# Attention with a routed feed-forward block: the last chunk's normed tiles on another engine, and the order of the tail

### What does this kernel compute?

```python
x = layernorm(x + softmax(causal(Q @ K.T * scale)) @ V)
scores = softmax(x @ gate_w.T)
idx = top_k(scores + gate_bias, 2)
y = sum over e of gate_e * ((silu(x @ w1[e].T) * (x @ w3[e].T)) @ w2[e].T)
z = (silu(x @ sw1.T) * (x @ sw3.T)) @ sw2.T        # two shared experts of width 128
out = layernorm(x + y + z)                         # mean and variance over 128, eps 1e-5
```

### What does the change do?

- Tiles 8 to 11 are finished by ACT, o = rstd2 * y2 + bias in one operation a tile, with bias = -mean * rstd2, which DVE makes in one small operation (`norm2_scaled_mean`). DVE applies tiles 12 to 15 only, in two parts of two tiles.
- The stores of tiles 0 to 3 and 4 to 7 are issued by SyncE, that of tiles 8 to 11 by ACT.
- The last `down` (chunk 2) runs its 16 products by step: all four tiles with the first h, then all four with the second, and it waits for each h by itself.
- DVE's list of calls for the tail has another order: `h_step(21)` directly behind `h_step(20)`, the Newton operations between the statistics of the chunks, the routed adds of tiles 14 and 15 behind the factor.
- The warm-up tile is 128x128 in place of 128x512; the eight warm-up products read it four times over.

```diff
--- before.py
+++ after.py
@@ -96,11 +96,11 @@
 
     FACTORS = [(8, 12), (12, 14), (14, 16)]
     ACT_FACTORS = [(0, 8)]
-    PARTS = [(8, 12), (12, 14), (14, 15), (15, 16)]
-    ACT_PARTS = [(0, 4), (4, 8)]
+    PARTS = [(12, 14), (14, 16)]
+    ACT_PARTS = [(0, 4), (4, 8), (8, 12)]
     ACT_CENTRED = [(0, 4), (4, 8)]
     STATS = [(0, 4), (4, 8), (12, 14), (8, 12), (14, 16)]
-    MEANS = [(t0, t1) for t0, t1 in STATS if any(a <= t0 and t1 <= b for a, b in ACT_PARTS)]
+    MEANS = [(t0, t1) for t0, t1 in STATS if any(a <= t0 and t1 <= b for a, b in ACT_CENTRED)]
     VARS = [part for part in STATS if part not in MEANS]
 
     def upto_last(calls, part):
@@ -234,7 +234,7 @@
         y_out = sb("y_out", [P, YRING, CT, D])
         y_back = sb("y_back", [P, NCH, CT, TOPK, D])
         zeros = y_back[:, :, :, :, :].rearrange("p f t k d -> p (f t k d)")[:, 0:REGION // ZEROS]
-        warm = sb("warm", [P, C], bf16)
+        warm = sb("warm", [P, P], bf16)
         act_dummy = sb("act_dummy", [P, 5])
         less_mean = sb("less_mean", [P, NT])
         y2 = y1
@@ -280,6 +280,7 @@
         half_sd2_ready, rstd2_by_dve = sem("half_sd2_ready"), sem("rstd2_by_dve")
         rstd2_ready, o_ready, stored = sem("rstd2_ready"), sem("o_ready"), sem("stored")
         centred_ready, o_by_act = sem("centred_ready"), sem("o_by_act")
+        less_mean_scaled = sem("less_mean_scaled")
 
         block = ctx.enter_context(nc.Block())
 
@@ -331,16 +332,22 @@
                 sp.dma_start(out.rearrange("b (t p) d -> p (b t) d", p=P)[:, t0:t1, :], o[:, t0:t1, :]
                              ).then_inc(stored, 16)
 
+            def store_scaled(k):
+                sp.wait_ge(o_by_act, k + 1)
+                t0, t1 = ACT_PARTS[k]
+                sp.dma_start(out.rearrange("b (t p) d -> p (b t) d", p=P)[:, t0:t1, :], o[:, t0:t1, :]
+                             ).then_inc(stored, 16)
+
             for u in range(NU):
                 sp.wait_ge(scattered[u], 16 * CT * len(UNITS[u]) * TOPK)
                 for k in range(RG[u]):
                     if k == FG:
                         sp.wait_ge(rows_ready, u + 1)
                     load_x(RG0[u] + k)
+            store_scaled(0)
+            store_scaled(1)
             store(0)
             store(1)
-            store(2)
-            store(3)
             sp.wait_ge(stored, 16 * (len(PARTS) + len(ACT_PARTS)))
 
         @block.gpsimd
@@ -571,6 +578,14 @@
                 act.wait_ge(rstd2_by_dve, upto_last(ACT_FACTORS, ACT_PARTS[k]))
                 for g in range(t0, t1):
                     last = nc.scalar.activation(o[:, g, :], y2[:, g, :], ACT.Identity, scale=rstd2[:, g:g + 1])
+                last.then_inc(o_by_act, 1)
+
+            def finished(k):
+                t0, t1 = ACT_PARTS[k]
+                act.wait_ge(less_mean_scaled, 1)
+                for g in range(t0, t1):
+                    last = nc.scalar.activation(o[:, g, :], y2[:, g, :], ACT.Identity, bias=less_mean[:, g:g + 1],
+                                                scale=rstd2[:, g:g + 1])
                 last.then_inc(o_by_act, 1)
 
             def store_scaled(k):
@@ -709,9 +724,9 @@
             half_sd2_tiles(0)
             centred(1)
             scaled(0)
-            store_scaled(0)
             scaled(1)
-            store_scaled(1)
+            finished(2)
+            store_scaled(2)
 
         @block.vector
         def _(dve):
@@ -1129,6 +1144,14 @@
                 after(("mean2", k))
                 nc.vector.tensor_scalar(less_mean[:, g0:g1], mv2[:, g0:g1, 0], -1.0, None, ALU.mult
                                         ).then_inc(mean2_ready, 1)
+
+            def norm2_scaled_mean(k):
+
+                g0, g1 = ACT_PARTS[k]
+                after(("mean2", STATS.index(ACT_PARTS[k])))
+                dve.wait_ge(rstd2_ready, upto_last(FACTORS, ACT_PARTS[k]))
+                nc.vector.scalar_tensor_tensor(less_mean[:, g0:g1], mv2[:, g0:g1, 0], -1.0, rstd2[:, g0:g1],
+                                               ALU.mult, ALU.mult).then_inc(less_mean_scaled, 1)
 
             def norm2_var(k):
                 g0, g1 = STATS[k]
@@ -1467,34 +1490,33 @@
             norm2_less_mean(0)
             shared_sum(1, to=True)
             h_step(20)
+            h_step(21)
             routed_first(3, 0, 2, to=True)
-            h_step(21)
             norm2_stats(1, last="shared")
+            norm2_mean(1)
+            norm2_less_mean(1)
             routed_second(3, 0, 2)
+            shared_sum(2, to=True)
+            newton2_inverse(0)
+            norm2_stats(3, last="shared")
+            newton2_ratio(0)
+            norm2_stats(2)
+            norm2_mean(3)
+            newton2_root(0)
+            norm2_var(3)
+            norm2_mean(2)
+            newton2_factor(0)
+            norm2_var(2)
             routed_first(3, 2, 3, to=True)
-            norm2_mean(1)
-            shared_sum(2, to=True)
-            norm2_stats(2)
-            norm2_less_mean(1)
-            norm2_stats(3, last="shared")
             routed_first(3, 3, 4, to=True)
-            norm2_mean(3)
-            newton2_inverse(0)
-            norm2_mean(2)
-            newton2_ratio(0)
-            norm2_var(3)
-            norm2_var(2)
-            newton2_root(0)
+            routed_second(3, 2, 3)
             routed_second(3, 3, 4)
-            routed_second(3, 2, 3)
-            newton2_factor(0)
             norm2_stats(4)
+            norm2_scaled_mean(2)
             norm2_mean(4)
             norm2_var(4)
             norm2_apply(0)
             norm2_apply(1)
-            norm2_apply(2)
-            norm2_apply(3)
 
         @block.tensor
         def _(pe):
@@ -1647,7 +1669,9 @@
 
             def down(j):
                 kind, n, s = STEPS[j]
-                pe.wait_ge(h_ready, 1 + (j if kind == "r" else max(STEP_OF["s", n, k] for k in range(SH))))
+                by_step = (kind, n) == Z_USES[-1]
+                if not by_step:
+                    pe.wait_ge(h_ready, 1 + (j if kind == "r" else max(STEP_OF["s", n, k] for k in range(SH))))
                 use = Z[kind, n]
                 if use:
                     pe.wait_ge(z_free, use)
@@ -1655,10 +1679,14 @@
                     pe.wait_ge(y1_ready, NT)
                 if kind == "s":
                     pe.wait_ge(ld_ws[2], 16)
-                    for t in range(CT):
-                        for k in range(SH):
-                            last = mm(ps_z[:, P * t:P * (t + 1)], h[:, h_place(STEP_OF["s", n, k]), P * t:P * (t + 1)],
-                                      ws[2][:, P * k:P * (k + 1)], start=k == 0, stop=k == SH - 1)
+
+                    for k, t in ([(k, t) for k in range(SH) for t in range(CT)] if by_step else
+                                 [(k, t) for t in range(CT) for k in range(SH)]):
+                        if by_step and t == 0:
+                            pe.wait_ge(h_ready, 1 + STEP_OF["s", n, k])
+                        last = mm(ps_z[:, P * t:P * (t + 1)], h[:, h_place(STEP_OF["s", n, k]), P * t:P * (t + 1)],
+                                  ws[2][:, P * k:P * (k + 1)], start=k == 0 and not (by_step and t),
+                                  stop=k == SH - 1 and not (by_step and t < CT - 1))
                 else:
                     for t in range(tiles_of(n)):
                         last = mm(ps_z[:, P * t:P * (t + 1)], h[:, h_place(j), P * t:P * (t + 1)],
@@ -1667,7 +1695,7 @@
 
             pe.wait_ge(warm_ready, 1)
             for _ in range(WARM):
-                mm(ps_m[:, :], warm[:, 0:P], warm[:, :], start=True, stop=True)
+                mm(ps_m[:, :], warm[:, :], warm[:, :].unsqueeze(1).to_broadcast([P, CT, P]), start=True, stop=True)
             pe.wait_ge(ld_watt, 16)
             pe.wait_ge(ld_xT[0], 16)
             project(0, 0, ps_s[:, 0, 0:C]).then_inc(kq_made, 1)
```

### What does the profiler show before the change?

The page is one execution under the profiler, slowest core; times in us unless marked ns, Lnnn a source line. Parts: engine busy times, 40 slices in busy tenths (PEclk is TensorE's granted clock), DMA queues, the critical chain, the costliest instruction groups (busy, mean ns, idle before and its releaser), DMA issues.

```text
span 143.6 us, 2913 instructions
## 1 busy us (share of the span) xinstructions
PE 128.6 (90%) x860; PEld 101.8 (71%) x860; DVE 96.8 (67%) x435; ACT 70.2 (49%) x147; POOL 78.8 (55%) x110
## 2 busy tenths in 40 slices
PE   6999999999999999899999999989999999996000
PEld 2366666898767767879998997979999956565000
DVE  5035748668867997499579785782178574699970
ACT  3147346472366537573974435225464352217460
POOL 6400009302377887723776177577777787777440
PEclk9999999999999999999999999999999999999955
DMA  3499999999811111126443476658564385211145
GB/s 96 128 288 322 292 405 433 408 429 415 364 48 51 45 55 37 62 67 189 140 133 114 142 216 181 201 135 248 167 185 112 88 222 130 57 45 50 37 127 167
DMA packets 26256, 25.24 MB, mean 176 GB/s; under 512 B 2304, under 2 KB 23808, under 8 KB 25216
## 3 DMA queue, kind: packets, MB, share of 16 engines
q1 hardware_dynamic: 15696, 16.59, 34.7%
q0 software_dynamic: 2048, 4.20, 10.4%
q10 hardware_dynamic: 8496, 4.27, 10.1%
HBM read 9.91 MB, written 15.14 MB: 174 GB/s over the span
## 4 chain that ended last, share of the span: by engine, by line
PE 63%; DVE 9%; POOL 7%; issue 5%; SPq 4%; DMA 3%; ACT 3%; DVEq 2%; ACTq 0%; POOLq 0%
PE ps_z L1573 11%; PE ps_s L1641 11%; PE ps_s L1535 10%; POOL y_back L405 7%; PE ps_z L1664 7%; PE ps_t L1550 5%; PE ps_m L1506 3%; SPq L326 3%; PE ps_m L1670 3%; PE ps_s L1634 2%; PE ps_t L1611 2%; PE ps_s L1506 2%; PE ps_m L1510 2%; PE ps_m L1587 2%; ACT xs L573 2%
## 5 line engine op out<-in xcount | busy, mean ns | idle before, releaser
L394 POOL DMA_INDIRECT xs_scratch<-x,slots x32 | 31.6, 986 | 12.6 <-issue 9.1
L405 POOL DMA_INDIRECT y_back<-ys_scratch,rows_y x32 | 30.6, 955 | 11.1 <-issue 10.5
L369 POOL TENSOR_TENSOR rstd<-ve,minus_half 128x1 f32<-128x1 f32 (+1 forms) x13 | 7.9, 612 | 32.2 <-DVE ve L776 32.1
L1037 DVE TENSOR_TENSOR h<-silu,ps_s 128x512 f32<-128x512 f32 (+1 forms) x22 | 14.6, 664 | 12.2 <-PE ps_s L1641 5.8
L536 ACT ACTIVATE silu<-ps_s 128x512 f32<-128x512 f32 (+1 forms) x22 | 12.8, 584 | 16.3 <-PE ps_s L1634 9.6
L1573 PEld LDWEIGHTS ps_z<-v,pT 128*128 128x128 f32 x144 | 17.5, 192 | 3.5 <-issue 2.3
L1573 PE MATMUL ps_z<-v,pT 128*128 128x128 f32 x144 | 19.4, 280 | 0.2 <-issue 0.2
L1535 PE MATMUL ps_s<-kT,qT 128*128 128x512 f32 (+3 forms) x48 | 18.2, 492 | 0.0
L730 DVE TENSOR_REDUCE negmax<-ps_s 128x1 f32<-128x128 f32 (+7 forms) x16 | 12.0, 751 | 8.0 <-PE ps_s L1537 8.0
L502 ACT ACTIVATE probs<-ps_s,negmax 128x128 f32<-128x128 f32 (+7 forms) x16 | 11.9, 742 | 7.3 <-DVE negmax L730 7.0
L543 ACT COPY y_out<-ps_z 128x512 f32<-128x512 f32 (+1 forms) x14 | 7.9, 564 | 14.7 <-PE ps_z L1664 14.4
(11 more groups left out here) (145 smaller groups left out, 226.0 us busy)
## 6 DMA issues: line engine op xcount, KB each, us to landing
xs_scratch<-y_back SPq DMA_DIRECT2D x2, 4160.0 KB, 20.1
ys_scratch<-y_out ACTq DMA_DIRECT2D x11, 256.0 KB, 3.1
x_in<-xs_scratch SPq DMA_DIRECT2D x29, 64.0 KB
x_in<-xs_scratch SPq DMA_DIRECT2D x6, 256.0 KB, 3.3
xs<-in_x_dram SPq DMA_DIRECT2D x2, 512.0 KB, 6.7
ys_scratch<-y_out ACTq DMA_DIRECT2D x3, 192.0 KB, 2.4
xT<-in_xT_dram SPq DMA_DIRECT2D x2, 256.0 KB, 3.9
xT<-in_xT_dram SPq DMA_DIRECT2D x1, 512.0 KB, 6.8
```

The costliest lines, as they stand in the source:

```text
L394: nc.gpsimd.indirect_dma_start(xs_dram[f // 2], bass.IndirectOffsetOnAxis(slots[:, f, k, t:t + 1], 0), x1[:, CT * f + t, :], None).then_in ...
L405: nc.gpsimd.indirect_dma_start(y_back[:, f, t, k, :], None, ys_dram[u], bass.IndirectOffsetOnAxis(rows_y[:, k, f, t:t + 1], 0)).then_inc(g ...
L1037: nc.vector.tensor_tensor(h[:, h_place(j), 0:w], silu[:, j % 2, 0:w], ps_s[:, j % 2, C:C + w], ALU.mult).then_inc(h_ready, 1)
```

### What were the times without the change?

| what | value |
|---|---|
| time, median of 3 runs | 144.71 us (144.17 to 145.08) |
| the profiled execution: its own time | 145.37 us |
| the profiled execution: span in the profile | 143.6 us |
| busy: PE, DVE, ACT, POOL | 128.6, 96.8, 70.2, 78.8 us |
| POOL's last gather issue (3, 3, second) | 132.59 us, for 0.95 us |
| last weight product of the run (`down(20)`) ends | 132.48 us |
| ACT multiplies tiles 0 to 3, then 4 to 7 | from 136.23 us, from 138.02 us |
| DVE applies tiles 8 to 15 | 136.94 to 139.08 us |

### What was predicted before the run?

The prediction took a relay of DVE, ACT and 1 MB of output stores to bound the end. It counted 0.7 us from the stores and at most 0.1 us from the warm-up, and forecast 143.9 us (143.0 to 144.9).

### What happened to the run time?

New time over old: 1.0046, so close to no change.

| | before | after |
|---|---|---|
| time, median of 16 runs | 145.00 us (144.17 to 145.69) | 145.57 us (144.99 to 146.34) |
| ratio, after to before | | 1.0046, 95% interval 1.0025 to 1.0067 |
| the profiled execution: its own time, its span | 145.37 us, 143.6 us | 145.37 us, 143.5 us |

The change made the kernel 0.5% slower, and the time lies outside the range that was given. So the traces are compared from a common point near the end, not from the start of the span: the start of DVE's shared sum of chunk 1.

A forecast was written before the change was run, and what follows sets the result against it.

The forecast's parts named there:

- The step that failed first: Output stores at the kernel's end: first bytes flow 1 us sooner, last end at about 141.2 instead of 141.9 us: 0.7 us.
- The term that set the time: DVE's tail: statistics of the last two tiles come 0.4 us later, so its last tiles end near 138.9 us, before 139.08.
- two others: DVE's tail: two adds of routed outputs said to move in front of the factor for tiles 0 to 7, four behind.
- The last products: Chunk 2's matrix products: wait 0.84 us for the last h; half need only the h before, so end about 0.9 us sooner.
- The factor for tiles 0 to 7: DVE's norm factor near the end: reached 0.9 us sooner, so ACT starts its tiles at about 135.3 instead of 136.23 us.
- ACT's twelve tiles: ACT's normed tiles at the end: twelve at 0.32 us take it to about 139.2 us, when its last store leaves.
- 0.1 us at most: Start of the kernel: the smaller warm-up tile shortens one short fill, counted as 0.1 us at most.

### Why was the prediction wrong?

**The main cause.** The time of this kernel ends with POOL, not with the stores. In each of the eight traces POOL's closing drain ends 5.3 us behind POOL's last operation. Before the change that was at 143.4 us, while SyncE was through with the stores at 142.8. The change gave DVE another order of work, in which the variance of tiles 14 and 15, which POOL's last power waits for, comes later. Counted from the shared sum of chunk 1, this power ends 0.50 us later in the changed kernel (10.68 instead of 10.18 us), and the kernel became 0.67 us slower (ratio 1.0046). The order alone, put into the kernel before, cost 1.3 us (ratio 1.0088); the changed kernel with the old order stood at the time of before (0.9998). Three powers more on POOL that nothing reads, each 0.7 us, cost about 2 us beside the changed kernel (2.2 by the medians), with no store waiting for them.

**The step that failed first** said that the bytes of the stores flow sooner, the last end at about 141.2 instead of 141.9 us, and the kernel gains these 0.7 us. The bytes did end sooner, at 140.9 us. But the step took all of the 1.7 us between the last byte and the end of the span as a tail of the stores. Only 0.9 us of it is that (SyncE is through 0.9 us behind the last byte in both traces); the other 0.8 us was a wait for POOL, and the change stretched it to 1.7 us. The chain that the profile prints did not show it: over busy work alone, it ended with ACT's last tile in the kernel before. The Trainium skill, in "VectorE: DVE Perf Modes", section "The DRAIN you can't avoid", describes drains of about 12 ns on all five engines that the runtime places before and after a program. SyncE's of 13 ns is as short; POOL's of 6073 ns is not. These drains belong to a line of the kernel, so they need not be the ones that the page means.

**The term that set the time was seen and put aside.** The prediction said that the statistics of the last two tiles come 0.4 us later, and then asked only when DVE's last tiles end. From the shared sum of chunk 1 the last variance ends 9.88 us later instead of 9.12: 0.76, nearly twice the 0.4. Of this, 0.26 us is hidden, because before, POOL was still at the power in front when the variance came. The other 0.50 us reach the end through the drain. The direction does not rest on one pair of traces: the last variance ends 9.00 to 9.18 us behind that point in the four traces with the old order, and 9.86 to 10.15 us in the four with the new one.

**Why the order costs more than its sum of operations.** The prediction moved durations: four routed adds behind the factor 1/sd of tiles 0 to 7, "two others" in front of it. In the diff no others move in front. The rows show that the place counts too: put into the kernel before, the new order makes the same 45 operations of DVE take 10.15 us instead of 9.12. A wait of 0.49 us for ACT's silu, which two adds used to fill, is new, and one of 0.29 us for the products is gone; the rest of the 1.03 us is spread over neighbours that need each other's result, read from the rows and not tested one by one. The same section of the Trainium skill has the semaphore between chained operations cost nothing extra, for eight equal copies. Here the order differs and not only the semaphores, and the traces do not separate the two.

**What was right, and what was sized too large.** The last products lost their 0.84 us wait for the second h, as forecast. The factor for tiles 0 to 7 was to come 0.9 us sooner; ACT began at 135.00 instead of 136.23 us, which is 0.6 us sooner counted from the shared sum (7.69 instead of 8.32 us). ACT's twelve tiles ran without a break, but from the same point its last store left 0.3 us later (11.70 instead of 11.42 us). SyncE was through with the stores 14.49 us behind the shared sum instead of 14.89: 0.4 us where the forecast had 0.7. With POOL's powers left out of both kernels, so that the drain sets neither end, they took 144.19 us (before) and 144.25 us (changed), and no gain could be measured on the stores' side.

**The warm-up tile** alone gave a ratio of 1.0008 (0.9980 to 1.0035): nothing that can be seen, as forecast (0.1 us at most).

**What stays open.** The order alone cost 1.3 us (0.84 to 1.7) where its one trace has 0.77 us, counted from the shared sum of chunk 1, and the whole change cost 0.67 us (0.36 to 0.97) where its trace has 0.50. Part of this may be one trace set against a median. The traces do not show which other part of the change gives back the 0.6 us between the two: the last variance ends 10.15 us behind the shared sum both with the order alone and in the trace of the changed kernel without POOL's powers. Other points to count from give other sizes: from the start of PE's last `up` products (127.71 and 126.79 us) the last power comes 0.82 us later in the changed kernel. The direction is the same from both. What POOL's drain does in its 5.3 us no run here shows.

### What carries over to other kernels?

Before costing a change at the end of a kernel, find what ends last among the closing drains and semaphores of all engines, not only the last store: an engine with no visible work can hold the end. Here each 0.1 us by which POOL finishes earlier is worth more than the same on the stores, until SyncE's wait comes last; before the change the two were 0.6 us apart (143.4 and 142.8 us). When operations of one engine are reordered, count the overlaps and waits between neighbours, and compare two traces from a common point near the change.

### What did the runs show of the hardware that was not expected?

- POOL's closing drain ends 5.3 us behind its last operation, whether that is a power of 128x2 (138.09, then 143.4 us) or the issue of a gather (132.99, then 138.3 us), and three more powers moved it by their full length. Of the other engines' drains those of DVE, 0.6 to 2.0 us long, end within 0.05 us of DVE's last operation in all eight traces (138.64 and 138.63 us in the changed kernel), ACT's takes 0.15 us and SyncE's 13 ns. So POOL alone has this tail.
- The start of the kernel differs between executions of the same code. The first four projections on PE took 3.15 us in the trace of the kernel before, and 1.99 us in that of the same kernel without POOL's last powers, which has the same code up to there:

```profile
4.64 3.15 PE L1506 MATMUL ps_s<-xT,watt 128*128 128x512 f32 x4
```

```profile
4.68 1.99 PE L1503 MATMUL ps_s<-xT,watt 128*128 128x512 f32 x4 [0.20 <-DMA watt<-in_w_att_dram]
```

The column of the granted clock shows 1.00 for 4.6 to 7.0 us in both. Over all traces it is 1.98 to 3.17 us in the five with the small warm-up tile and 1.99 to 3.15 us in the three with the large one, so the difference does not follow from the tile. Its cause, and whether it is why single executions of one kernel lie 1.5 us apart (144.17 to 145.69), no run here shows.
